# Attention weights kept raw and split where they are used, and another order of work ahead of the first routing

## The edit

The two parts of W_in are no longer made in the head and no longer pass through DRAM. The first unit's slice and the V part are loaded raw near the end of f1's experts and split there by ACT and DVE; for the later units SP fetches the raw slice, DVE rounds it and GpSimd makes the rest. In the head, the statistics of groups 1 and 2 come before the tiles of group 1 and those of group 3 before the tiles of group 2; ACT takes roots 1 and 2 together, and loads the Sigmoid table before the last four copies; two parts of the first shared product follow group 0 on PE in place of warm matmuls; SP interleaves loads of expert weights and copies of X with the stores of the normalised tiles.

```diff
         def pe_route(e, f):
-            pe_shared_up(e, f, 0, (2,) if f.n else (1, 2))
+            pe_shared_up(e, f, 0, (2,))
...
         def pe_value(e, i, third):
-                    e.wait_ge(s_aw, 32)
+                    e.wait_ge(w_lo, 2)
         def pe_project(e, u, k, third):
-                    e.wait_ge(s_wqk, 32 * u + 32)
+                    e.wait_ge(w_lo, u + 2 if u else 1)
...
         def pe(e):
-                if g < 2:
-                    pe_warm(e, 2)
-                if g == 2:
-                    pe_shared_up(e, f1, 0, (0,))
+                if g == 0:
+                    pe_shared_up(e, f1, 0, (0, 1))
...
-        def act_cast(e, c):
-            e.wait_ge(s_wf[c], 16)
-            e.copy(wh[c][:, :], wf[c][:, :].bitcast(F32)).then_inc(w_hi, 1)
+        def act_first_weights(e):
+            e.wait_ge(f_d, E)
+            e.wait_ge(s_wqk, 32)
+            e.copy(wqk[:, 0, :, :, :], qk0[:, :, :, :]).then_inc(w_hi, 1)
+            e.wait_ge(s_wv, 16)
+            e.copy(wv[0][:, :, :], v0[:, :, :]).then_inc(w_hi, 1)
 
         def act_route(e, f):
-            e.preload_act_table(ACT.Sigmoid)
+            if f.n:
+                e.preload_act_table(ACT.Sigmoid)
...
-            if not f.n:
-                act_cast(e, 3)
...
         def act(e):
-            for g in range(4):
-                act_root(e, f1, g)
-                for i in range(4 * g, 4 * g + 4):
-                    act_tile(e, f1, i)
-                    if i in (5, 8, 10):
-                        act_cast(e, (5, 8, 10).index(i))
+            act_root(e, f1, 0)
+            for i in range(4):
+                act_tile(e, f1, i)
+            act_root(e, f1, 1)
+            act_root(e, f1, 2)
+            for i in range(4, 8):
+                act_tile(e, f1, i)
+            act_root(e, f1, 3)
+            for i in range(8, 12):
+                act_tile(e, f1, i)
+            e.preload_act_table(ACT.Sigmoid)
+            for i in range(12, 16):
+                act_tile(e, f1, i)
             act_route(e, f1)
             act_experts(e, f1)
+            act_first_weights(e)
...
-        def dve_rest(e, c):
-            e.wait_ge(w_hi, c + 1)
-            e.tensor_tensor(wf[c][:, :], wf[c][:, :].bitcast(F32), wh[c][:, :].bitcast(F32), ALU.subtract).then_inc(w_lo, 1)
+        def dve_first_weights(e):
+            e.wait_ge(w_hi, 1)
+            e.tensor_tensor(wqk[:, 1, :, :, :], qk0[:, :, :, :], wqk[:, 0, :, :, :].bitcast(F32), ALU.subtract).then_inc(w_lo, 1)
+            e.wait_ge(w_hi, 2)
+            e.tensor_tensor(wv[1][:, :, :], v0[:, :, :], wv[0][:, :, :].bitcast(F32), ALU.subtract).then_inc(w_lo, 1)
+
+        def dve_weights(e, u):
+            e.wait_ge(s_wqk, 32 * u + 32)
+            e.tensor_copy(wqk[:, 0, :, :, :], qkr[:, :, :, :]).then_inc(w_hi, 1)
...
         def dve_attention(e):
+                    if j == 11 and u + 3 < NU:
+                        dve_weights(e, u + 3)
...
         def dve(e):
+            for i in range(4):
+                dve_moments(e, f1, i)
+            dve_root(e, f1, 0)
             for g in range(4):
                 for i in range(4 * g, 4 * g + 4):
-                    dve_moments(e, f1, i)
-                dve_root(e, f1, g)
-                for i in range(4 * g, 4 * g + 4):
                     dve_tile(e, f1, i)
-            for c in range(3):
-                dve_rest(e, c)
+                for k in {0: (1, 2), 1: (3,)}.get(g, ()):
+                    for i in range(4 * k, 4 * k + 4):
+                        dve_moments(e, f1, i)
+                    dve_spread(e, f1, k)
+                if g < 3:
+                    dve_root(e, f1, g + 1, False)
             dve_route(e, f1)
             dve_experts(e, f1)
+            dve_first_weights(e)
...
+        def pool_weights(e, u):
+            e.wait_ge(w_hi, u + 2)
+            e.tensor_tensor(wqk[:, 1, :, :, :], qkr[:, :, :, :], wqk[:, 0, :, :, :].bitcast(F32), ALU.subtract).then_inc(w_lo, 1)
+
         def pool_attention(e):
+            e.wait_ge(w_lo, 2)
...
+                    if j == 12 and u + 3 < NU:
+                        pool_weights(e, u + 3)
...
         def sp_experts(e, f):
-            load(e, f, NR - 2)
+            if f.n:
+                load_up(e, f, NR - 2)
+            load_down(e, f, NR - 2)
...
-        def store_part(e, c):
-            e.wait_ge(w_lo, c + 1)
-            for a, src in enumerate((wh[c], wf[c])):
-                e.dma_start(wp_d[:, a, c, :], src[:, :].bitcast(F32)).then_inc(s_wd, 16)
-
         def fetch(e, u):
+            w = W_in.rearrange("(p c) n -> p c n", c=4)
             for k in range(2):
                 o = D * k + 128 * (u % 4)
-                e.dma_start(wqk[:, :, :, k, :].bitcast(F32).rearrange("p a c n -> p (a c) n"),
-                            wp_d[:, :, :, o:o + 128].rearrange("p a c n -> p (a c) n")).then_inc(s_wqk, 16)
+                to = (qkr if u else qk0)[:, :, k, :]
+                e.dma_start(to, w[:, :, o:o + 128]).then_inc(s_wqk, 16)
+
+        def first_weights(e):
+            e.wait_ge(f_gu, 2 * 24 + 2)
+            fetch(e, 0)
+            e.dma_start(v0[:, :, :], W_in.rearrange("(p c) n -> p c n", c=4)[:, :, 2 * D:3 * D]).then_inc(s_wv, 16)
...
         def sp_attention(e):
-            fetch(e, 0)
             e.dma_start(rp[:, :, :], rope).then_inc(s_rp, 16)
             again(e, 1)
-            for k in range(2):
-                e.dma_start(wv[k][:, :, :].bitcast(F32), wp_d[:, k, :, 2 * D:3 * D]).then_inc(s_aw, 16)
             again(e, 2)
...
         def sp(e):
             for g in range(4):
                 e.dma_start(X[:, 4 * g:4 * g + 4, :],
                             x_rows[512 * g:512 * g + 512, :].rearrange("(i p) d -> p i d", p=128)).then_inc(s_x[g], 16)
-            load_router(e, f1)
-            for c in range(4):
-                e.dma_start(wf[c][:, :].bitcast(F32), W_in.rearrange("(p c) n -> p c n", c=4)[:, c, :]).then_inc(s_wf[c], 16)
-            load_shared(e, f1)
-            for i in range(NT):
-                store_xn(e, f1, i)
-            load(e, f1, 0)
-            for c in range(3):
-                store_part(e, c)
+                if g == 0:
+                    load_router(e, f1)
+                if g == 1:
+                    load_shared(e, f1)
             for g in range(4):
+                for i in range(4 * g, 4 * g + 4):
+                    store_xn(e, f1, i)
+                if g < 3:
+                    load(e, f1, g)
                 e.wait_ge(s_x[g], 16)
                 keep(e, f1, g)
-            e.wait_ge(s_wd, 16 * 6)
-            for q in (1, 2):
-                load(e, f1, q)
-            store_part(e, 3)
+            load(e, f1, 3)
             e.wait_ge(s_y, 64)
             load(e, f1, 4)
-            e.wait_ge(s_wd, 16 * 8)
-            load(e, f1, 3)
+            load_up(e, f1, 6)
             sp_experts(e, f1)
+            first_weights(e)
```

More of the change, by code:

```diff
@@ L104, in macaron_kernel @@
         s_c, s_ln, s_fw, s_gw = sem("s_c"), sem("s_ln"), sem("s_fw"), sem("s_gw")
-        s_wqk = sem("s_wqk")
-        s_wd = sem("s_wd")
-        s_aw, s_rp, s_wo = sem("s_aw"), sem("s_rp"), sem("s_wo")
+        s_wqk, s_wv, s_rp, s_wo = sem("s_wqk"), sem("s_wv"), sem("s_rp"), sem("s_wo")
         ya_d, yb_d, yc_d = [nc.dram_tensor(n, [T, D], F32, kind="Internal").ap() for n in ("ya_d", "yb_d", "yc_d")]
-        wp_d = nc.dram_tensor("wp_d", [128, 2, 4, 3 * D], F32, kind="Internal").ap()
         AW = 156 * KB
@@ L160, in macaron_kernel @@
         a_ST, a_exp, a_pv, a_dr, a_O, a_x2 = [sem("a_" + x) for x in ("ST", "exp", "pv", "dr", "O", "x2")]
-        wf = [at("wf", (66 + 12 * c) * KB, [128, 3 * D], F32R) for c in range(4)]
-        wh = [at("wh", (72 + 12 * c) * KB, [128, 3 * D], F32R) for c in range(4)]
-        s_wf = [sem(f"s_wf{c}") for c in range(4)]
+        qk0 = at("qk0", 35 * KB, [128, 4, 2, 128])
+        v0 = at("v0", 39 * KB, [128, 4, D])
+        qkr = at("qkr", AW + 4 * KB, [128, 4, 2, 128])
         w_hi, w_lo = sem("w_hi"), sem("w_lo")
@@ L215, in __init__ @@
                 f.osb = [at("osb", o + j * 2048, [CAP, D]) for j in range(4)]
-                f.osb += [at("osb", A1 + 32 * KB + j * 2048, [CAP, D]) for j in range(NO - 4)]
+                f.osb += [at("osb", A1 + 32 * KB + j * 2048, [CAP, D]) for j in range(3)]
+                f.osb.append(at("osb", 164 * KB if n == 0 else A1 + 38 * KB, [CAP, D]))
                 f.R = [at(f"R{j}", A2 + 4 * KB * j, [128, NT, E]) for j in range(7)]
@@ L991, in dve_route @@
             e.scalar_tensor_tensor(out=P1, in0=P2, scalar=float(T), in1=W, op0=ALU.mult, op1=ALU.add).then_inc(f_step, 1)
-            if not f.n:
-                dve_rest(e, 3)
             e.wait_ge(f_kT, f.n + 1)
```

## What the kernel has to compute

```python
x = x + 0.5 * ffn(layernorm(x))
x = x + attn(layernorm(x))        # attn normalises again (ln_w, ln_b) and adds its own input
x = x + 0.5 * ffn(layernorm(x))

def ffn(x):                       # T tokens
    scores = sigmoid(x @ gate_w)                  # 64 experts in 8 groups of 8
    # 4 groups by the sum of their two best (score + bias), then the 6 best experts in them;
    # weights: scores of the 6, normalised, x 2.5; at most 96 tokens an expert, in token order
    y = sum over experts: w * (silu(xe @ w_gate[e]) * (xe @ w_up[e])) @ w_down[e]
    return y + silu(x @ ws_gate) * (x @ ws_up) @ ws_down      # shared expert

def attn(X):                      # 16 heads of 32
    Q, K, V = split(layernorm(X) * ln_w + ln_b @ W_in)        # W_in: 512 x 1536
    Q, K = rope(Q), rope(K)
    return softmax(Q K^T / sqrt(32)) V @ W_out + X
```

## Baseline

| | |
|---|---|
| measured, median of 3 runs | 1328.16 us (1322.1 to 1328.85) |
| profiled execution | 1323.56 us, span 1321.3 us |
| PE busy | 1214.5 us (92%) |
| DVE busy | 619.9 us (47%) |
| ACT busy | 509.1 us (39%) |
| POOL busy | 503.4 us (38%) |
| DMA moved | 307.31 MB, mean 233 GB/s |
| chain that ended last | PE 74%, DVE 8%, DMA 6%, issue 4%, ACT 4%, POOL 2% |

### Profiler output for the unedited kernel

How to read it: one execution, slowest core, us unless ns; L and a number is a source line. 1 busy time by engine, 2 the same in 40 slices (tenths; PEclk the granted TensorE clock), 3 DMA queues, 4 the chain that set the end, 5 groups by cost and what they waited for, 6 DMA issues and landing times.

```text
span 1321.3 us, 26369 instructions
## 1 busy us (share of the span) xinstructions
PE 1214.5 (92%) x10296; PEld 785.6 (59%) x10296; DVE 619.9 (47%) x1154; ACT 509.1 (39%) x1302; POOL 503.4 (38%) x407
## 2 busy tenths in 40 slices
PE   7999999999986889999999999999998999999970
PEld 5533777677664665655665565564335777777650
DVE  5994122222224767777677776633890222222120
ACT  2412111111112377888788878751222111111100
POOL 0043455555542363343233223000213555555543
PEclk8998999999998999999999999999998999999995
DMA  9899999999998944344534533331949999999977
GB/s 331 328 392 342 330 318 322 325 322 319 310 298 218 312 107 112 82 113 106 135 85 109 148 92 81 83 135 57 364 168 306 329 320 327 323 322 320 321 158 133
DMA packets 199451, 307.31 MB, mean 233 GB/s; under 512 B 21665, under 2 KB 120353, under 8 KB 199329
## 3 DMA queue, kind: packets, MB, share of 16 engines
q1 hardware_dynamic: 165712, 237.53, 55.8%
q0 software_dynamic: 23808, 57.69, 19.0%
q10 hardware_dynamic: 9808, 10.42, 2.4%
HBM read 222.47 MB, written 61.87 MB: 215 GB/s over the span
## 4 chain that ended last, share of the span: by engine, by line
PE 74%; DVE 8%; DMA 6%; issue 4%; ACT 4%; POOL 2%; SPq 0%; ACTq 0%; DVEq 0%; POOLq 0%
PE ps L376 21%; PE ps L392 12%; PE ps L441 5%; PE ps L484 4%; PE ps L472 4%; PE ps L452 4%; PE ps L498 4%; PE ps L359 4%; PE ps L427 2%; PE ps L324 2%; PE ps L323 2%; PE ps L535 2%; PE ps L286 2%; DMA ya_d<-osb,tok 2%; ACT ps L751 1%
## 5 line engine op out<-in xcount | busy, mean ns | idle before, releaser
L376 PE MATMUL ps<-bufT,gu 128*64 128x96 f32 x6144 | 308.1, 257 | 14.6 <-issue 12.1
L376 PEld LDWEIGHTS ps<-bufT,gu 128*64 128x64 f32 x6144 | 290.4, 174 | 31.0 <-issue 22.1
L1128 DVE TENSOR_REDUCE Mx<-ps 128x1 f32<-128x512 f32 x256 | 170.7, 684 | 76.1 <-PE ps L452 75.8
L751 ACT ACTIVATE ps<-ps,Mx 128x512 f32<-128x512 f32 x256 | 174.6, 684 | 39.0 <-DVE Mx L1128 38.4
L392 PE MATMUL ps<-wd,h 64*96 64x512 f32 x768 | 180.4, 602 | 3.2 <-DVE osb L1045 3.2
L1035 DVE TENSOR_TENSOR h<-sg,ps 128x288 f32<-128x288 f32 x64 | 29.1, 455 | 318.8 <-PE ps L376 276.3
L764 ACT ACTIVATE PT<-ps 128x512 f32<-128x512 f32 x256 | 158.2, 618 | 49.3 <-PE ps L472 46.9
L706 ACT COPY bufT<-ps 128x384 f32<-128x384 f32 x128 | 60.3, 476 | 292.2 <-PE ps L359 180.8
L1257 POOL DMA_INDIRECT buf<-xn_d,tok x128 | 129.8, 1014 | 98.9 <-issue 54.0
L1045 DVE TENSOR_SCALAR osb<-ps,gt 96x512 f32<-96x512 f32 x128 | 89.9, 742 | 138.6 <-PE ps L392 127.5
L452 PE MATMUL ps<-St 96*128 96x512 f32 x256 | 119.2, 483 | 8.9 <-ACT ps L751 6.4
(11 more groups left out here) (157 smaller groups left out, 1626.0 us busy)
## 6 DMA issues: line engine op xcount, KB each, us to landing
gu<-in_L_ffn_w_gate SPq DMA_DIRECT2D x128, 384.0 KB
gu<-in_L_ffn_w_up SPq DMA_DIRECT2D x128, 384.0 KB
wd<-in_L_ffn_w_down SPq DMA_DIRECT2D x192, 256.0 KB
St<-HL SPq DMA_DIRECT2D x186, 128.0 KB, 2.3
wqk<-wp_d SPq DMA_DIRECT2D x32, 512.0 KB, 5.2
xn_d<-XN SPq DMA_DIRECT2D x24, 256.0 KB, 3.8
X<-in_L_attn_X SPq DMA_DIRECT2D x4, 1024.0 KB, 10.7
ya_d<-X SPq DMA_DIRECT2D x4, 1024.0 KB, 19.1
```

The source lines that it names most:

```text
L376: t = e.matmul(bk[64 * k:64 * k + 64, CAP * j:CAP * j + CAP], gu[:, 2 * k + m, c, j:F:3], f.bufT[(2 * q + k) % 4][:, c, :], start=(c == 0) ...
L751: e.activation(bk, bk, ACT.Exp, bias=Mx[:, qt, hl:hl + 1], accum_out=Dn[:, qt, hl:hl + 1]).then_inc(a_den, 1)
L1128: e.tensor_reduce(Mx[:, qt, hl:hl + 1], bank((4, 5, 7)[n % 3]), AX, ALU.max, negate=True).then_inc(a_max, 1)
```

## Measured

New time over old: 1.0153, so slower.

The changed kernel takes 1347.67 us (median of 10 runs, 1344.03 to 1365.76) against 1327.94 us (10 runs, 1321.82 to 1331.88): ratio 1.0153, 95% interval 1.0132 to 1.0174. It is slower by some 20 us. The ratio and its interval are taken over the fast runs, so the run of 1365.76 us is left out of them. The profiled execution took 1349.01 us, span 1347.2 us.

A forecast was written before the change was run, and what follows sets the result against it. It took the head as bound by DVE's routing chain waiting for stores, and the experts by busy PE with DMA full. Terms +5, -3, -4, +2 summed to about 0 to -3 us; predicted 1325 us, range 1312 to 1338.

The forecast's parts named there:

- The DVE chain waits for the stores: Head: routing's DVE chain waits for normalised rows 12 to 15 to be stored behind 20 MB, starting 5 us later: +5.
- the way to 1340 us: Head: late DVE chain idles PE between shared products, its clock falls, keys come late: 1340 us; slower had chance 0.23.
- The start of attention: Start of attention: 3 MB of split weights no longer fetched among the reloads, where a stack took 3.99 us: -4.
- The copies in the units: Attention units: DVE copies 1024 columns 13 times; some shows, as PE's weight loads wait for ACT 20.8 us: +2.
- The traffic that left the head: First experts: 9 MB of W_in work leaves the head, queue empty before first gather; gathers and scatter tail gain: -3.

## Looking back

### Why the prediction was wrong

The forecast was 1325 us, in a range to 1338 us (its terms, +5, -3, -4 and +2 us, add up to 0, and it stood 3 us below that); measured are 1347.67 us, ratio 1.0153 to the kernel before. The main cause is the order of work on two engines that run in program order: SP's queue in the head, where the last stores of normalised tiles stood behind three expert loads and copies of X (DVE idle for 21.3 us, its routing chain 8.8 us later than before), and GpSimd at the start of attention, where the split of the third unit's weights stood behind 12.1 us of additions and fill (attention falls 10.1 us further behind before its third unit). With the stores put ahead of the loads, the first units' subtractions moved from GpSimd to DVE and PE kept busy with small products in the routing, the kernel with weights kept raw took 1329.28 us (1.0046 of the kernel before).

- **The DVE chain waits for the stores: right in kind, too small.** The forecast put 20 MB ahead of them at 400 GB/s and a start 5 us late; it was 8.8 us. The bytes were about right, the rate was too high: up to 57.4 us DMA moved 20.8 MB, 363 GB/s on average, with 64 to 364 GB/s in the first 16.9 us. The last stores, of tiles ready at 36.5 us, were issued from 44.7 us only, since SP stood 1.0 to 1.3 us for each load's issue; but DMA had no gap before 74 us, so what set their landing was their place in the queue. With the stores put ahead of the loads and nothing else moved, the chain started 13.0 us earlier, at 44.7 us. On the page "DMA: Bandwidth & Descriptors" of the Trainium skill, section on queues, rings and completion order, descriptors are consumed in ring order on each DMA engine; the trace agrees: the four stores stood behind loads issued from 36.9 us and landed at 55.3 to 57.5 us, in the order of their issue.
- **PE's clock was put at the wrong place.** The forecast named a late chain, with PE idle and its clock low, as the way to 1340 us. In the changed kernel PE idled 13.9 us there and its clock was at half for 13.7 us, but it was back before the keys (the routing's transposes on PE) and cost nothing: the shared expert's third product, which waits for DVE, was done 1.5 us ahead of them. It was the early chain that met the clock: with the stores first, in the execution that was traced (1355.6 us), PE idled 3.9 us ahead of the keys, then ran its shared down products at half clock for 34.1 us. The median there was 1344.42 us; two of the four runs took 1337.0 us, at a higher mean clock. With 17 small products in that pause, and GpSimd's order in attention changed as well, the clock stayed at 1.00 and the routing's token lists came 13.1 us earlier than without these products. By the page "TensorE: Matmul & The Clock Gate" of the Trainium skill, part 1, on the clock gate, the throttled state is the resting one and activity releases it; the trace agrees on the fall after a pause, and not on the release, since PE was busy 34.0 of 34.0 us at half clock.
- **The start of attention was to gain 4 us and lost 10: this is the step that failed most.** It was argued from bytes in the queue (3 MB less) and it set GpSimd's subtraction off the path. The transfer of a stack (the rotated halves that PE multiplies for the scores) took as long as before (3.96 us against 3.99), so the bytes had not been the limit. And GpSimd is idle most of attention (165 of 420 us busy), but not there: eight residual additions and a fill, 12.1 us, stand ahead of the third unit's subtraction. PE waited 5.9 us for that subtraction, which ended at 494.28 us. Of the 10.1 us lost from unit 0 to unit 2, 6.9 were idle time of PE, and 3.2 were the same matmuls taking longer, at a mean granted clock of 0.87 against 0.94. With the subtraction put ahead of the additions the wait of 5.9 us was gone, but PE then waited 3.9 us for the rotation behind them, and 4.0 us of the loss came back; with the first units' subtractions on DVE (and the head mended as above) the whole loss from unit 0 to unit 2 was gone (1.5 us behind at one, 1.4 at the other).
- **The copies in the units: right in size, not by the wait named.** Forecast 2 us, seen 2.2 us (22.6 to 24.8 us behind between units 3 and 15). With fetch, copy and subtraction left out for these units the distance stayed at 20.2 to 20.3 us, and the time, 1349.56 us, was no better. The forecast took the cost from PE's weight loads that wait for ACT; these waits hardly grew (21.9 us, from 20.8). The 2.2 us came in two steps of 1.0 us, at units 7 and 11, and the chain of waits ahead of unit 7 runs through DVE, with the copy (0.60 us) in it.
- **The traffic that left the head was to give 3 us in the first experts; it cost 2.7.** PE's side did gain: DVE's last eviction of an expert's result is only 3.7 us behind, from 8.8 at the first. But the stage ends with the scatters, each of which waits for the one two before it; they went from 8.8 us behind to 11.5, and GpSimd's waits for scatters to land grew from 75.7 to 84.1 us. In the kernel with the subtractions on DVE too, the last eviction was 7.7 us ahead of the kernel before and the last scatter 0.1 us behind. Why the scatters landed no sooner stays open.

The profiled executions lie 25.5 us apart and the medians 19.7 us; the 6 us between the two are the spread of single executions, so the sizes above hold only as well as that.

### What to carry to other kernels

Before moving loads up in an in-order queue, look what stands behind them: a small store that releases the next stage goes first. An engine's idle share over a stage says nothing of one unit of it; read the timeline of the engine at the very place where the new instruction goes. And when a wait is taken away, look what ran in its shadow: here the earlier chain exposed PE to a pause of 3.9 us, and a few useless products in it kept what the earlier chain had won.

### What the hardware showed unexpectedly

- After a pause of 3.86 us PE ran 34.1 us at half the clock while busy 34.00 of 34.00 us, on products that ran at full clock in the kernel before, where the pause at this place was 0.61 us.
- The same program took from 1337.0 to 1355.6 us with the stores first: 1355.6 and 1351.8 us at a mean granted clock of 0.951 and 0.953, and twice 1337.0 us at 0.963 and 0.961. One stretch of 34.1 us at half clock makes 0.013 of such a mean (an estimate). What decides whether a run has it was not tried.
- GpSimd's subtraction of 128x1024 took 2.34 to 2.40 us, DVE's of the same size in the first split 1.21 us, and 2.19 us while GpSimd's additions ran beside it.
- SP stood 0.46 to 0.50 us for the issue of an expert load in the kernel before, just after DMA had been idle (42.4 to 44.5 us), and 1.0 to 1.3 us in the changed kernel, when DMA was full (36.9 to 41.7 us).
